# A transformer layer with experts on eight cores: in-place row buffers for the first norm, and two of 16 weight pieces per expert converted ahead, not six

## The diff under test

Three things. The 7 row buffers of the first sums and norm (3 `xb`, 2 `rr`, 2 `x2f`) become one ring of seven, `rows`, in which a tile is loaded, summed and normed in place; x loads start earlier, the small operations between statistics and norm are fewer on GpSimd, and ScalarE evicts the older transpose before it waits for the norm, not after. The list of pieces converted per expert goes from six to two of 16; conversion steps in attention go from 6 to 5 per step of two heads (7 steps), and those in the shared blocks are gone. The slots of pieces 11 to 14 are permuted, and each of the last pieces waits for its own rows' stores. The gathers of rows for the next block move from pieces 9 and 12 to 7 and 11.

```diff
-SLOTS = (5, 6, 7, 8, 9, 10, 11, 12, 13, 14, 15, 0, 1, 2, 3, 4)
+SLOTS = (5, 6, 7, 8, 9, 10, 11, 12, 13, 14, 15, 3, 0, 1, 2, 4)
-CONV_E = (1, 4, 7, 9, 12, 15)
+CONV_E = (11, 14)
+BO_AT = {STEPS * 7 + 2 + 2 * tt: tt for tt in range(7)}
-    xb = [at("xb0", [128, D], F32, slot_off(0)), at("xb1", [128, D], F32, slot_off(0) + 4096),
-          at("xb2", [128, D], F32, slot_off(3))]
-    rr = [at(f"rr{i}", [128, D], F32, slot_off(1) + 4096 * i) for i in range(2)]
-    x2f = [at(f"x2f{i}", [128, D], F32, slot_off(2) + 4096 * i) for i in range(2)]
+    rows = [at(f"rows{i}", [128, D], F32, slot_off(k) + 4096 * h)
+            for i, (k, h) in enumerate(((2, 0), (2, 1), (3, 0), (0, 0), (0, 1), (1, 0), (1, 1)))]
@@ sync
         def load_xb(tt):
-            if tt >= 3:
-                sp.wait_ge(p_ev, evac_count(U_O[(tt - 3, 1)]))
-            sp.dma_start(out=xb[tt % 3][:, :],
-                         in_=d["x"][tt * 128:(tt + 1) * 128, :]).then_inc(xb_ld[tt % 3], 16)
-
+            if tt >= 7:
+                sp.wait_ge(x2b_rdy, tt - 6)
+                sp.wait_ge(x2_st[tt % 7], 16 * (tt // 7))
+            sp.dma_start(out=rows[tt % 7][:, :],
+                         in_=d["x"][tt * 128:(tt + 1) * 128, :]).then_inc(xb_ld[tt % 7], 16)
+
+        sp.wait_ge(p_mm, UBASE[7])
+        sp.wait_ge(p_ev, UBASE[7])
+        for tt in range(3):
+            load_xb(tt)
         sp.wait_ge(rope_rdy, 64)
         sp.wait_ge(p_ev, UBASE[8])
-        for tt in range(3):
+        for tt in range(3, 7):
             load_xb(tt)
...
@@ gpsimd
         def rstd(q):
-
-            m = mv[q % 2]
+            m = mv[q % 4]
             pool.wait_ge(mv_rdy, q + 1)
-            if q >= NT + 2:
-                pool.wait_ge(yo_rdy, q - NT - 1)
-            pool.tensor_tensor(m[:, 2:3], m[:, 1:2], cst[:, 1:2], ALU.add).then_inc(pw_s, 1)
-            pool.wait_ge(pw_s, 3 * q + 1)
             pool.tensor_tensor(m[:, 3:4], m[:, 2:3], cst[:, 2:3], ALU.pow).then_inc(pw_s, 1)
-            pool.wait_ge(pw_s, 3 * q + 2)
-            pool.tensor_tensor(m[:, 4:5], m[:, 0:1], m[:, 3:4], ALU.mult).then_inc(pw_s, 1)
-            pool.wait_ge(pw_s, 3 * q + 3)
-            pool.tensor_tensor(m[:, 5:6], m[:, 4:5], cst[:, 3:4], ALU.mult).then_inc(rstd_rdy, 1)
+            pool.wait_ge(pw_s, q + 1)
+            pool.tensor_scalar(m[:, 4:5], m[:, 0:1], m[:, 3:4], cst[:, 3:4], ALU.mult,
+                               ALU.mult).then_inc(rstd_rdy, 1)
...
-            if j < 7 and l in (2, 8, 14, 21, 28, 34):
+            if j < 7 and l in (2, 9, 17, 25, 32):
                 convert(1)
...
         pool.wait_ge(av_mm, NSTEP)
+        for n in range(1, 6):
+            fetch_shared(n)
...
-        pool.wait_ge(p_ev, NU_DVE)
-        pool.wait_ge(x2f_rdy, NT)
-        pool.wait_ge(x2b_rdy, NT)
+        pool.wait_ge(xb_rdy, NT)
+        pool.wait_ge(x2_st[2], 16 * 2)
         fetch_shared(11)
+        pool.wait_ge(x2_st[3], 16 * 2)
+        pool.wait_ge(x2_st[4], 16 * 2)
         fetch_shared(12)
...
         for n in range(KS - 1):
-            pool.wait_ge(h_mm, l1_unit(n, 3) + 1)
-            convert(3)
             pool.wait_ge(h_mm, l1_unit(n, 15) + 1)
-            convert(3)
...
-                if m in (9, 12) and b + 1 < NB:
-                    gather_x(b + 1, (m - 9) // 3)
+                if m in (7, 11) and b + 1 < NB:
+                    gather_x(b + 1, (m - 7) // 4)
@@ scalar
         for tt in range(TT_IN_ATT, NT):
-            act.wait_ge(rstd_rdy, tt + 1)
-            act.wait_ge(x2_st[tt % 2], 16 * (tt // 2))
-            act.activation(out=x2f[tt % 2][:, :], in_=rr[tt % 2][:, :], func=AF.Identity,
-                           scale=mv[tt % 2][:, 3:4], bias=mv[tt % 2][:, 5:6]).then_inc(x2f_rdy, 1)
-            act.wait_ge(x2b_st[tt % 4], 16 * (tt // 4))
-            act.wait_ge(p_mm, U_T[tt - 4] + 1)
-            act.activation(out=x2b[tt % 4][:, :], in_=rr[tt % 2][:, :], func=AF.Identity,
-                           scale=mv[tt % 2][:, 3:4], bias=mv[tt % 2][:, 5:6]).then_inc(x2b_rdy, 1)
             if tt - 2 >= TT_IN_ATT:
                 u = U_T[tt - 2]
                 act.wait_ge(p_mm, u + 1)
                 act.activation(out=xT.rearrange("p (c s) -> p c s", c=8)[:, :, (tt - 2) * 128:(tt - 1) * 128],
                                in_=pP[u % 2][:, :].bitcast(BF16).rearrange("p (c s) -> p c s", c=8),
                                func=AF.Copy).then_inc(p_eva, 1)
+            act.wait_ge(rstd_rdy, tt + 1)
+            act.wait_ge(x2b_st[tt % 4], 16 * (tt // 4))
+            act.wait_ge(p_mm, U_T[tt - 4] + 1)
+            act.activation(out=x2b[tt % 4][:, :], in_=rows[tt % 7][:, :], func=AF.Identity,
+                           scale=mv[tt % 4][:, 3:4], bias=mv[tt % 4][:, 4:5]).then_inc(x2b_rdy, 1)
+            act.activation(out=rows[tt % 7][:, :], in_=rows[tt % 7][:, :], func=AF.Identity,
+                           scale=mv[tt % 4][:, 3:4], bias=mv[tt % 4][:, 4:5]).then_inc(x2f_rdy, 1)
```

More of the change, by code:

```diff
@@ L248, in build_nc @@
     P0 = XT0 + 32768
-    A0 = P0 + 9216
+    A0 = P0 + 9248
     END = 229344
@@ L304, in build_nc @@
     bns = [keep(f"bns{i}", 12, F32) for i in range(2)]
-    mv = [keep(f"mv{i}", 8, F32) for i in range(2)]
+    mv = [keep(f"mv{i}", 8, F32) for i in range(4)]
     lg = keep("lg", 128, F32)
@@ L402, in build_nc @@
     ctx_rdy = sem("ctx_rdy")
-    xb_ld = [sem(f"xb_ld{i}") for i in range(3)]
+    xb_ld = [sem(f"xb_ld{i}") for i in range(7)]
     xb_rdy = sem("xb_rdy")
     bn_s = sem("bn_s")
+    ag_s = sem("ag_s")
     mv_rdy = sem("mv_rdy")
@@ L410, in build_nc @@
     x2b_rdy = sem("x2b_rdy")
-    x2_st = [sem(f"x2_st{i}") for i in range(2)]
+    x2_st = [sem(f"x2_st{i}") for i in range(7)]
     x2b_st = [sem(f"x2b_st{i}") for i in range(4)]
@@ L508, in load_xb @@
         def load_xb(tt):
-            if tt >= 3:
-                sp.wait_ge(p_ev, evac_count(U_O[(tt - 3, 1)]))
-            sp.dma_start(out=xb[tt % 3][:, :],
-                         in_=d["x"][tt * 128:(tt + 1) * 128, :]).then_inc(xb_ld[tt % 3], 16)
+            if tt >= 7:
[7 more added lines that the diff above has]
+            load_xb(tt)
         sp.wait_ge(rope_rdy, 64)
         sp.wait_ge(p_ev, UBASE[8])
-        for tt in range(3):
+        for tt in range(3, 7):
             load_xb(tt)
         for tt in range(NT):
-            if tt + 3 < NT:
-                load_xb(tt + 3)
             sp.wait_ge(x2f_rdy, tt + 1)
             sp.dma_start(out=x2d[tt * 128:(tt + 1) * 128, :],
-                         in_=x2f[tt % 2][:, :]).then_inc(x2_st[tt % 2], 16)
+                         in_=rows[tt % 7][:, :]).then_inc(x2_st[tt % 7], 16)
             sp.wait_ge(x2b_rdy, tt + 1)
@@ L526, in _ @@
                          in_=x2b[tt % 4][:, :]).then_inc(x2b_st[tt % 4], 16)
+            if tt >= 1 and tt + 6 < NT:
+                load_xb(tt + 6)
         sp.wait_ge(ctx_rdy, 32)
@@ L536, in load_xr @@
                          in_=x2d[T * 128:(T + 1) * 128, :]).then_inc(xr_ld[T % 2], 16)
-        sp.wait_ge(x2_st[0], 16 * 8)
-        sp.wait_ge(x2_st[1], 16 * 8)
+        for i in range(7):
+            sp.wait_ge(x2_st[i], 16 * len(range(i, NT, 7)))
         load_xr(0)
@@ L684, in add_bo @@
         def add_bo(tt):
-            pool.wait_ge(xb_ld[tt % 3], 16 * (tt // 3 + 1))
-            pool.tensor_tensor(xb[tt % 3][:, :], xb[tt % 3][:, :], bo_b[:, :], ALU.add).then_inc(xb_rdy, 1)
+            pool.wait_ge(xb_ld[tt % 7], 16 * (tt // 7 + 1))
+            pool.tensor_tensor(rows[tt % 7][:, :], rows[tt % 7][:, :], bo_b[:, :], ALU.add).then_inc(xb_rdy, 1)
         def rstd(q):
-            m = mv[q % 2]
+            m = mv[q % 4]
             pool.wait_ge(mv_rdy, q + 1)
-            if q >= NT + 2:
-                pool.wait_ge(yo_rdy, q - NT - 1)
-            pool.tensor_tensor(m[:, 2:3], m[:, 1:2], cst[:, 1:2], ALU.add).then_inc(pw_s, 1)
-            pool.wait_ge(pw_s, 3 * q + 1)
             pool.tensor_tensor(m[:, 3:4], m[:, 2:3], cst[:, 2:3], ALU.pow).then_inc(pw_s, 1)
-            pool.wait_ge(pw_s, 3 * q + 2)
-            pool.tensor_tensor(m[:, 4:5], m[:, 0:1], m[:, 3:4], ALU.mult).then_inc(pw_s, 1)
-            pool.wait_ge(pw_s, 3 * q + 3)
-            pool.tensor_tensor(m[:, 5:6], m[:, 4:5], cst[:, 3:4], ALU.mult).then_inc(rstd_rdy, 1)
+            pool.wait_ge(pw_s, q + 1)
+            pool.tensor_scalar(m[:, 4:5], m[:, 0:1], m[:, 3:4], cst[:, 3:4], ALU.mult,
+                               ALU.mult).then_inc(rstd_rdy, 1)
         def cast_x2b(tt):
@@ L706, in cast_x2b @@
             pool.wait_ge(x2f_rdy, tt + 1)
-            pool.tensor_copy(x2b[tt % 4][:, :], x2f[tt % 2][:, :]).then_inc(x2b_rdy, 1)
+            pool.tensor_copy(x2b[tt % 4][:, :], rows[tt % 7][:, :]).then_inc(x2b_rdy, 1)
         def fetch_shared(n):
@@ L756, in _ @@
                             rstd(tt)
-                            add_bo(tt + 3)
                             cast_x2b(tt)
+                            if tt + 5 >= 7:
+                                add_bo(tt + 5)
```

(45 more changed lines are left out.)

## The computation

```python
# attention: 16 heads of 64, rotary positions, causal mask
x = layernorm(x + (softmax(q @ k.T / 8 + mask) @ v) @ Wo + bo)
# feed-forward: a shared expert and the best 2 of 8 experts, inner width 4096
logits = relu(x @ Wr1 + br1) @ Wr2 + br2
tg, ti = top_k(softmax(logits), 2);  tg = softmax(tg / 2)
out = silu(x @ Ws1 + bs1) @ Ws2 + bs2
for e in range(8):
    w = sum(tg * (ti == e))
    out = out + w * (silu(x @ We1[e] + be1[e]) @ We2[e] + be2[e])
x = layernorm(x + out)
```

## The kernel as it stood

| | |
|---|---|
| median of 3 runs | 2648.4 us (2640.31 to 2661.27) |
| profiled execution, its own time | 2636.22 us |
| span of its slowest core | 2634.3 us (cores: 2612.2 to 2634.3) |
| TensorE busy | 2316.8 us, 88% |
| VectorE, ScalarE, GpSimd busy | 20%, 31%, 34% |
| mean granted TensorE clock of that core | 0.952 |
| chain that ended last | TensorE 78%, another core or an unknown queue 7%, DMA 5%, issue 3%, VectorE 3% |

### One profiled run, no edit

The page is one execution under the profiler, slowest core; times in us unless marked ns, Lnnn a source line. Parts: engine busy times, 40 slices in busy tenths (PEclk is TensorE's granted clock), DMA queues, the critical chain, the costliest instruction groups (busy, mean ns, idle before and its releaser), DMA issues.

```text
span 2634.3 us, 42727 instructions; the slowest of 8 cores (2612.2 to 2634.3 us)
## 1 busy us (share of the span) xinstructions
PE 2316.8 (88%) x16148; PEld 1433.3 (54%) x16148; DVE 533.5 (20%) x812; ACT 823.6 (31%) x1368; POOL 882.9 (34%) x981
## 2 busy tenths in 40 slices
PE   6999999285893599967799999997999999999997
PEld 4444443032562366644566666665666666666664
DVE  2566555162010000000000000000000000000364
ACT  2666667133330022211222222221222222222222
POOL 4555455163100402312233333332333333332342
PEclk9999999697896799989999999999999999999999
DMA  9999999745799667999711681998149781115863
GB/s 167 126 112 114 116 114 110 109 161 190 224 119 121 97 88 142 211 213 215 165 33 42 136 193 53 206 209 191 34 100 215 168 186 39 34 41 174 272 227 127
DMA packets 112387, 368.51 MB, mean 140 GB/s; under 512 B 52288, under 2 KB 52672, under 8 KB 89152
## 3 DMA queue, kind: packets, MB, share of 16 engines
q0 software_dynamic: 80112, 289.47, 61.7%
q1 hardware_dynamic: 32080, 76.32, 8.4%
HBM read 888.29 MB, written 117.48 MB: 382 GB/s over the span
## 4 chain that ended last, share of the span: by engine, by line
PE 78%; another core or an unknown queue 7%; DMA 5%; issue 3%; DVE 3%; ACT 1%; POOL 1%; DVEq 0%; POOLq 0%; ACTq 0%; SPq 0%
PE pS L1133 31%; PE pP L1115 21%; PE pC L1115 11%; PE pP L951 4%; PE pS L1019 2%; PE pC L1049 2%; DMA xb<-x 2%; DMA xrow<-x2bd,tls 2%; PE pP L928 2%; PE pM L1053 2%; PE pP L987 1%; DMA xst<-x 1%; PE pM L1148 1%; DVE sumS L1378 1%
## 5 line engine op out<-in xcount | busy, mean ns | idle before, releaser
L1133 PE MATMUL pS<-wsl,hb 128*128 128x512 bf16 x3968 | 900.4, 381 | 84.0 <-DVE yev L1432 51.7
L1115 PE MATMUL pP<-xT,wsl 128*128 128x256 bf16 x5296 | 653.4, 275 | 26.0 <-DMA wsl<-w1r,iw 14.9
L1133 PEld LDWEIGHTS pS<-wsl,hb 128*128 128x128 bf16 x3968 | 389.0, 98 | 513.5 <-issue 96.4
L1115 PEld LDWEIGHTS pP<-xT,wsl 128*128 128x128 bf16 x5296 | 520.2, 99 | 117.8 <-issue 32.7
L1258 ACT ACTIVATE hb<-pP,b1e 128x256 bf16<-128x256 f32 x491 | 232.7, 474 | 681.7 <-PE pP L1115 663.0
L1229 ACT ACTIVATE et<-pS,cst 128x1024 bf16<-128x1024 f32 (+1 forms) x320 | 297.7, 983 | 223.7 <-PE pS L1019 135.9
L1115 PE MATMUL pC<-xT,wsl 128*128 128x256 bf16 x2640 | 347.7, 275 | 16.8 <-ACT hb L1258 13.4
L1115 PEld LDWEIGHTS pC<-xT,wsl 128*128 128x128 bf16 x2640 | 259.8, 99 | 62.3 <-issue 18.9
L827 POOL DMA_INDIRECT wsl<-cve,iwc x138 | 136.5, 989 | 361.0 <-PE pS L1133 164.1
L1258 ACT ACTIVATE hb<-pC,b1e 128x256 bf16<-128x256 f32 x245 | 116.2, 474 | 362.1 <-PE pC L1115 339.5
L1573 DVE COPY xT<-pM 128x1024 bf16<-128x1024 bf16 x46 | 31.8, 691 | 938.4 <-PE pM L1148 914.2
(11 more groups left out here) (158 smaller groups left out, 1422.3 us busy)
## 6 DMA issues: line engine op xcount, KB each, us to landing
wsl<-cvs POOLq DMA_DIRECT2D x32, 1024.0 KB
cve<-w1r POOLq DMA_DIRECT2D x24, 1024.0 KB
cve<-w2r POOLq DMA_DIRECT2D x24, 1024.0 KB
ysd<-yev SPq DMA_DIRECT2D x46, 512.0 KB
cvs<-w1r POOLq DMA_DIRECT2D x8, 1024.0 KB, 24.7
cvs<-w2r POOLq DMA_DIRECT2D x8, 1024.0 KB, 27.4
xb<-x SPq DMA_DIRECT2D x16, 512.0 KB, 3.9
x2d<-x2f SPq DMA_DIRECT2D x16, 512.0 KB, 2.7
```

What stands on the lines that cost most here:

```text
L1115: mm = pe.matmul(ring[q % 3][:, 0:256], w[:, c * 1024 + k * 128:c * 1024 + k * 128 + 128], xT[:, k * S + col0:k * S + col0 + 256], start=( ...
L1133: mm = pe.matmul(pS[t][:, nn * 512:nn * 512 + 512], h[:, kc * 256 + t * 128:kc * 256 + t * 128 + 128], w[:, kc * 1024 + nn * 512:kc * 1024 ...
```

## Timing with the edit

Change in run time: -2.8%.

The changed kernel takes 2566.51 and 2570.95 us where the kernel before takes about 2640 to 2660: ratio 0.972, 95% interval 0.966 to 0.978. The spans of the two profiled executions differ by 64.9 us (2634.3 and 2569.4 us).

The account below looks back on a forecast made before the run. The prediction took TensorE's time as set by serial row tiles, conversions' DMA traffic in the shared blocks, and DMA throughput for one-block experts. Savings 40 + 55 - 65 and about 6 gave 36 us less: 2612 us, range 2575 to 2655.

Parts of the forecast that it names:

- the term for the x loads: Where the change acts: x loads and shorter chains of DMA together were to save about 6 us.
- row tiles: Serial loop behind attention: an estimated 6 us a tile instead of 11.4, about 40 us less over eight tiles.
- the stop in the shared blocks: First shared blocks: TensorE's 51.7 us wait behind an x2row load goes, with the slow clock after it, 55 us less.
- the experts' loads: Experts' stretch: four more float32 pieces add 14 us a load, hidden with two blocks; five loads cost 65 us.
- 35 places in attention: Seven conversion steps of five hold all 32 pieces, so none is left for the shared blocks.
- The way to a slower kernel: Experts' loads: float32 pieces cost 10 us each when all cores read, loads lose 130 us, time 2680 us; slower 0.11.

## Looking back

### Why the prediction had the direction right and half of the size

The main cause of the gain is the same in two places. Loads of 512 KB that SyncE asks for starve while GpSimd's conversions from HBM to HBM keep the DMA engines full, and TensorE stops for about 50 us each time. With the conversions' part of the change alone, attention ended 48.9 us earlier and the shared stretch (the blocks of the shared expert ahead of the experts) was 55.0 us shorter; with everything but that part, both stops stayed, at 50.0 and 51.4 us. What the change pays for this is 55.5 us in the experts' stretch, for four more float32 pieces in each load of an expert.

The forecast was 2612 us, 36 us less than before, in a range from 2575 to 2655. The kernel took 2566.51 and 2570.95 us, just under that range.

- The step that failed is the term for the x loads. The prediction counted three terms (row tiles, the stop in the shared blocks, the experts' loads) and put about 6 us for x loads and shorter chains together. The last attention step, in which TensorE waited 49.6 us for a context tile that GpSimd could not make while it stood before an x load of 37 us, was no term at all. Attention ended at 529.7, not 586.5 us, in the median core, 57 us earlier: 48.9 us of it came with the conversions' part alone, and the early x loads and the row buffers gave 2.9 us alone and 7.9 us on top of it. With the measured sizes the sum is 57 + 27 + 49 - 55.5 = 77.5 us for the median core, where the forecast was 36 us. The other three terms sum to 20.7 us, where 40 + 55 - 65 = 30 had been forecast, so they were too high together by 9 us. In the trace of the kernel before, the list of waits named GpSimd's context tile as what TensorE waited for, and what GpSimd itself had waited for stood in the same list, as a load of x, 67.5 us in all: the chain has to be followed one step further.
- The stop in the shared blocks (51.7 us behind an x2row load that was waited for 56 us) was read rightly. Forecast 55 us, measured 49.1 us; with the shared blocks' conversions left out of the kernel before, and nothing else touched there, 52.1 us.
- The experts' loads: forecast 14 us more for a load and 65 us in all. Measured 16 us for a load that stands alone (98 to 114 us of full DMA; the forecast had taken 90 us for the first) and 55.5 us in the stretch, because the two-block experts hide it nearly, as forecast. With six pieces read as bfloat16 again the stretch fell by 57.3 us, so there is no other cause in it.
- The row tiles: forecast 40 us, measured 27.1 us. The loop itself is as quick as the forecast 6 us a tile; the difference is an x load of 15.75 us that waits behind five weight pieces that the changed kernel asks for just before. With these fetched later the eight row tiles took 48.7 us, 40.0 less than before.
- That 35 places in attention take all 32 conversions was right, but it was used for the shared blocks only. The same count says that attention's queue is empty at its end: DMA share from 440 to 480 us, core 3, was 0.99 before and 0.27 after.
- The way to a slower kernel, in which a float32 piece costs 10 us with all cores reading, did not come: 16 us for four pieces is 4 us for each above the price of a bfloat16 one.

The windows behind the point on attention's queue (length, busy of PE, PEld, DVE, ACT, POOL, clock, DMA share, GB/s; before, then after):

```profile
440.00:480.00 40.00, 25.70 (x200) 10.03 (x194) 16.40 (x22) 23.60 (x26) 12.42 (x12) 0.93 0.99 114
```

```profile
440.00:480.00 40.00, 32.69 (x243) 12.85 (x243) 20.82 (x29) 26.76 (x30) 28.85 (x18) 1.00 0.27 80
```

### What to carry to other kernels

Background copies were free here only until a small transfer that someone waits for was asked for beside them: loads of 512 KB were waited for 37 and 56 us behind conversions and 16 us behind weights, instead of 4, and asking for three of them 50 us earlier left TensorE's stop at 50.0 us. So count the background transfers against the time in which they must drain, and look for each foreground load that falls into their stretch. And when a wait names an engine that works in program order, ask what that engine was standing before; there the price of the true cause is found.

### What the runs showed of the hardware

- The DMA engines shared out packets about evenly, and not bytes: in the 38 us of the stop in attention, 122 packets of 33 KB from GpSimd's queue beside 132 of 4 KB from SyncE's, 4.00 MB beside 0.54 MB. By an estimate from these counts and a busy share of 94.2%, each turn of the large packets took 4.7 us, and a load of 512 KB had to wait for about 8 of them on each engine, 38 us beside the 37.14 us measured.
- A load asked for early does not pass the queue: with the row ring and the old conversions, three x loads of 512 KB took 69.0 us in the median from issue to landing, where the first x load took 4.46 us with the conversions' part of the change alone.
- Unexplained: in the shared blocks of the kernel after, core 3, ScalarE stands still from 755.4 to 790.8 us, with DMA nearly idle (share 0.10 in this row), while GpSimd issues 32 indirect scatters, and TensorE drops to 37.63 us busy of 70. The kernel before has the same in two parts, 13.55 and 20.53 us, and 43.06 us busy of 70. In the shared stretch TensorE's waits for ScalarE or under "issue" (nothing that the profile shows) are 28 to 39 us on cores 0 to 3 and 4 to 13 us on cores 4 to 7; before, 25 to 30 and 6 to 15 us. On cores 0 and 1 they grew by 12 and 9 us, which fits the smaller gain of these cores in the shared stretch, 42 us where the median core gained 49. The cause was not tried.

```profile
720.00:790.00 70.00, 37.63 (x257) 24.97 (x255) 4.93 (x6) 9.49 (x20) 30.82 (x32) 0.78 0.10 31
```

```profile
ACT hb L1255 <- remote: 35.4, 1, 35.4
```
